# A batched momentum scan: half-array slot sums, extra slots in VectorE's sums, and the gradient history written by GpSimd

## The edit

- The partition sums `hh` use two matmuls, each with 64 columns of ones, one for each half of the output partitions; the sums `yy` use two matmuls, each with 64 rows of ones and of the moving data, into two banks.
- Three sums over slots on VectorE take one slot more. In it lie: for z the base (copied by ScalarE), for the output the part `pred - v`, for the gradient the first part. The separate additions go away.
- The output and its gradient are formed straight from `past_y` and `ysum`, two half-width instructions each; the buffer `rest` goes away.
- VectorE no longer writes the history `hist_dz`. GpSimd does (`keep`), one step later in its order, and also forms `slope_w`, the slope times the weight, with which VectorE gets the newest slot's part of z in one product.
- ScalarE's loop is unrolled. Lines outside the cuts declare buffers and semaphores and renumber waits.

```diff
-        hh = lambda g: ps[:, 2 + g, 0:GW]
-        yy = lambda g: ps[:, 2 + g, GW:3 * GW]
+        hh = lambda g: ps[:, 2 + 4 * g, :].rearrange("p (b x) -> p b x", x=4 * NC)[:, :, NC:2 * NC]
+        yy = lambda g: ps[:, 2 + 4 * g:4 + 4 * g, :].rearrange("p c (b x) -> p c b x", x=4 * NC)[:, :, :, 0:NC]
...
+                    def keep(g, t, i):
+                        d = dh2 if c >= 1 else dh
+                        pool.wait_ge(d_ready, 2 * t + g + 1)
+                        pool.wait_ge(pool_step, 6 * t + 3 * g + 3)
+                        P.tensor_tensor(h_at(hist_dz, g, c, i), quads(d[:, g, :]), quads(slope[:, g, :]), ALU.mult).then_inc(dz_ready, 1)
...
+                            if i:
+                                keep(g, t - 1, i - 1)
...
-                            ins.then_inc(halves_ready, 1)
-                            pool.wait_ge(halves_ready, 2 * t + g + 1)
+                            ins.then_inc(pool_step, 1)
+                            pool.wait_ge(pool_step, 6 * t + 3 * g + 1)
                             P.tensor_tensor(four(prod[:, g, :, :], n)[:, 0], four(prod[:, g, :, :], n)[:, 0], four(prod[:, g, :, :], n)[:, 1], ALU.add).then_inc(prod_ready, 1)
                             P.tensor_tensor(hg[:, g, :], h_now[:, g, 0, :], sg[:, g, :], ALU.mult)
                             P.tensor_tensor(hs[:, g, :], h_now[:, g, 0, :], sg[:, g, :], ALU.add).then_inc(pool_step, 1)
-                            pool.wait_ge(pool_step, 2 * t + g + 1)
-                            P.tensor_tensor(slope[:, g, :], hs[:, g, :], hg[:, g, :], ALU.subtract).then_inc(slope_ready, 1)
-                        if not last:
-                            pool.wait_ge(g_rows_in[1 - k], ((t + 1) // 2) * 16 + 16)
+                            pool.wait_ge(pool_step, 6 * t + 3 * g + 2)
+                            P.tensor_tensor(slope[:, g, :], hs[:, g, :], hg[:, g, :], ALU.subtract).then_inc(pool_step, 1)
+                            if not last:
+                                pool.wait_ge(g_rows_in[1 - k], ((t + 1) // 2) * 16 + 16)
+                                pool.wait_ge(pool_step, 6 * t + 3 * g + 3)
+                                weight = g_row[:, 1 - k, 2 * GW * g:2 * GW * (g + 1)].rearrange("p (b s) -> p b s", s=NC)[:, :, i:i + 1].rearrange("p (c b) s -> p c (b s)", c=2)
+                                P.tensor_tensor(quads(slope_w[:, g, :]), quads(slope[:, g, :]), bc(weight.unsqueeze(1), 128, 2, 2, QB), ALU.mult).then_inc(slope_ready, 1)
+                        if i and not last:
                             for g in range(2):
+                                pool.wait_ge(dz_ready, 2 * t + g - 1)
                                 P.tensor_tensor(four(z_prod[:, g, :, :], n), upto(hist_dz, g, c, n), over(g_row[:, 1 - k, 2 * GW * g:2 * GW * (g + 1)], n), ALU.mult).then_inc(zprod_ready, 1)
 
...
+                    for g in range(2):
+                        keep(g, (c + 1) * NC - 1, NC - 1)
...
+                                act.wait_ge(h_ready, 2 * t + g + 1)
+                                A(h_at(hist_h, g, c, slot), quads(h_now[:, g, 0, :]), ACT.Copy).then_inc(h_stored, 1)
+                                if slot < NC - 1:
+                                    A(slot_of(z_prod, g, slot), base_at(g, t + 1), ACT.Copy).then_inc(base_kept, 1)
...
-                                mm = MM(hh(g), cols[:, b2, :], prod[:, g, 0, b2 * GW:(b2 + 1) * GW], start=b2 == 0, stop=b2 == 1)
+                                mm = MM(hh(g)[b2 * DM:(b2 + 1) * DM], cols[:, b2, b2 * DM:(b2 + 1) * DM], prod[:, g, 0, b2 * GW:(b2 + 1) * GW].rearrange("p (b s) -> p b s", s=NC), start=True, stop=True)
...
-                                mm = MM(yy(g)[:, b2 * GW:(b2 + 1) * GW], rows_[:, b2, :], y_prod[:, g, :], start=True, stop=True)
+                                mm = MM(yy(g)[:, b2], rows_[b2 * DM:(b2 + 1) * DM, b2, :], y_prod[b2 * DM:(b2 + 1) * DM, g, :].rearrange("p (b s) -> p b s", s=NC), start=True, stop=True)
...
-                        dve.wait_ge(zprod_ready, 2 * (t - c - 1) + g + 1)
-                        n = max(t - c * NC - 1, 1)
-                        s.link(V.reduce_sum(zsum[:, g, :], z_prod[:, g, :, :].rearrange("p a (b s) -> p (a b) s", s=NC)[:, :, 0:n], AX.X))
-                        s.mark(V.tensor_tensor(quads(z_before[:, g, :]), quads(zsum[:, g, :]), base_at(g, t), ALU.add))
-
-                    def hidden(s, g, t, i, k, turn):
-
-                        dve.wait_ge(g_rows_in[k], turn * 16 + 16)
-                        weight = g_row[:, k, 2 * GW * g:2 * GW * (g + 1)].rearrange("p (b s) -> p b s", s=NC)[:, :, i:i + 1].rearrange("p (c b) s -> p c (b s)", c=2)
-                        s.link(V.tensor_tensor(quads(zsum[:, g, :]), h_at(hist_dz, g, c, i), bc(weight.unsqueeze(1), 128, 2, 2, QB), ALU.mult))
-                        V.tensor_tensor(z[:, g, :], z_before[:, g, :], zsum[:, g, :], ALU.add).then_inc(z_ready, 1)
+                        n = t - c * NC - 1
+                        if n:
+                            dve.wait_ge(zprod_ready, 2 * (t - 2 * c - 2) + g + 1)
+                        dve.wait_ge(base_kept, 2 * (t - c - 1) + g + 1)
+                        s.mark(V.reduce_sum(z_before[:, g, :], z_prod[:, g, :, :].rearrange("p a (b s) -> p (a b) s", s=NC)[:, :, 0:n + 1], AX.X))
...
-                            s.mark(V.scalar_tensor_tensor(off[:, g, :], cols_at(M["v_y"], g, t), -2.0 / DM, pred[:, g, :], ALU.mult, ALU.add))
+                            s.mark(V.scalar_tensor_tensor(y_prod[:, g, :].rearrange("p (b s) -> p b s", s=NC)[:, :, n:n + 1].rearrange("p b s -> p (b s)"), cols_at(M["v_y"], g, t), -2.0 / DM, pred[:, g, :], ALU.mult, ALU.add))
...
-                            s.mark(V.tensor_tensor(part(y_prod[:, g, :], n), part(hh(g), n), part(y_w[:, g, :], n), ALU.mult))
+                            s.mark(V.scalar_tensor_tensor(part(y_prod[:, g, :], n), hh(g)[:, :, 0:n], 2.0 / DM, part(y_w[:, g, :], n), ALU.mult, ALU.mult))
...
-                        s.link(V.reduce_sum(ysum[:, g, :], part(y_prod[:, g, :], max(t - c * NC, 1)), AX.X))
+                        s.link(V.reduce_sum(ysum[:, g, :], part(y_prod[:, g, :], n + 1), AX.X))
...
                         if c >= 1:
                             dve.wait_ge(past_y_done, 2 * (t - NC) + g + 1)
-                            for b2 in range(2):
-                                h = slice(b2 * DM, (b2 + 1) * DM)
-                                ins = V.scalar_tensor_tensor(rest[h, g, :], past_y(g)[h, b2 * QB:(b2 + 1) * QB], 2.0 / DM, off[h, g, :], ALU.mult, ALU.add)
-                        else:
-                            ins = V.tensor_copy(rest[:, g, :], off[:, g, :])
+                        for b2 in range(2):
+                            h, o = slice(b2 * DM, (b2 + 1) * DM), slice(b2 * QB, (b2 + 1) * QB)
+                            if c >= 1:
+                                V.scalar_tensor_tensor(dy_now[h, g, 0, o], past_y(g)[h, o], 2.0 / DM, ysum[h, g, :], ALU.mult, ALU.add)
+                            else:
+                                V.tensor_copy(dy_now[h, g, 0, o], ysum[h, g, :])
+                        for b2 in range(2):
+                            h, o = slice(b2 * DM, (b2 + 1) * DM), slice(b2 * QB, (b2 + 1) * QB)
+                            if c >= 1:
+                                ins = V.scalar_tensor_tensor(y_at(g, c, i)[h], past_y(g)[h, o], 2.0 / DM, ysum[h, g, :], ALU.mult, ALU.add)
+                            else:
+                                ins = V.tensor_copy(y_at(g, c, i)[h], ysum[h, g, :])
                         s.link(ins)
-                        for b2 in range(2):
-                            h = slice(b2 * DM, (b2 + 1) * DM)
-                            V.scalar_tensor_tensor(dy_now[h, g, 0, b2 * QB:(b2 + 1) * QB], ysum[h, g, :], 2.0 / DM, rest[h, g, :], ALU.mult, ALU.add)
-                        V.scalar_tensor_tensor(y_at(g, c, i), ysum[:, g, :], 2.0 / DM, rest[:, g, :], ALU.mult, ALU.add).then_inc(dy_ready, 1)
-                        dve.wait_ge(dy_ready, 2 * t + g + 1)
...
-                            V.tensor_tensor(quads(first_part[:, g, :]), quads(first_h(g)), bc(cf.unsqueeze(1), 128, 2, 2, QB), ALU.mult)
+                            V.tensor_tensor(slot_of(prod, g, max(t - c * NC, 1)), quads(first_h(g)), bc(cf.unsqueeze(1), 128, 2, 2, QB), ALU.mult)
...
-                        s.link(V.tensor_tensor(four(prod[:, g, :, :], n), upto(hist_h, g, c, n), over(yy(g), n), ALU.mult))
-                        s.link(V.reduce_sum(dh[:, g, :], prod[:, g, :, :].rearrange("p a (b s) -> p (a b) s", s=NC)[:, :, 0:n], AX.X))
-
-                    def add_first(s, g, t):
-                        s.mark(V.tensor_tensor(dh2[:, g, :], dh[:, g, :], first_part[:, g, :], ALU.add))
+                        s.link(V.tensor_tensor(four(prod[:, g, :, :], n), upto(hist_h, g, c, n), bc(yy(g)[:, :, :, 0:n].unsqueeze(1), 128, 2, 2, QB, n), ALU.mult))
+                        if t:
```

(79 more changed lines are left out.)

5 lines of the change are left out of this document (1 added, 4 removed).

## The computation

```python
def _mlp(params, z):
    W0, W1, P0, P1 = params
    h = jax.nn.silu(z @ W0 + z @ P0)
    return h @ W1 + h @ P1

def loss_fn(params, kk, vv):
    return jnp.mean((_mlp(params, kk) - vv) ** 2)

def step(carry, xs):                       # one time step; 96 of them, each needs the one before
    cp, cm = carry
    k_t, v_t, q_t, a_t, th_t, e_t = xs
    g = jax.vmap(jax.grad(loss_fn))(cp, k_t, v_t)
    s = lambda c: c[:, :, None]
    nm = jax.tree_util.tree_map(lambda m, gg: m * s(e_t) - s(th_t) * gg, cm, g)
    np_ = jax.tree_util.tree_map(lambda p, m: p * (1.0 - s(a_t)) + m, cp, nm)
    return (np_, nm), jax.vmap(_mlp, in_axes=(0, 0))(np_, q_t)
```

## Where the time went without the edit

| | before |
|---|---|
| time, median of 3 runs | 4332.21 us (4331.56 to 4334.5) |
| profiled execution, its time | 4328.41 us |
| profiled execution, its span | 4326.4 us |
| TensorE (PE) busy over the span | 3612.6 us, 84% |
| VectorE (DVE) busy | 2502.8 us, 58%, 8299 instructions |
| GpSimd (POOL) busy | 735.1 us, 17%, 1900 instructions |
| ScalarE (ACT) busy | 549.9 us, 13%, 1173 instructions |
| mean granted TensorE clock | 0.742 of full speed |

### Its profile

One profiled execution on the slowest core, in us unless ns is written; L12 is line 12 of the kernel. 1 busy time (PEld: TensorE's weight loads), 2 busy tenths in 40 slices (PEclk: granted clock), 3 DMA queues, 4 the chain that ended last, 5 costly groups with the idle time before them and its releaser, 6 DMA issues. The chain is left out here.

```text
span 4326.4 us, 115888 instructions
## 1 busy us (share of the span) xinstructions
PE 3612.6 (84%) x47916; PEld 2983.2 (69%) x47916; DVE 2502.8 (58%) x8299; ACT 549.9 (13%) x1173; POOL 735.1 (17%) x1900
## 2 busy tenths in 40 slices
PE   6999999999999997887645576888998878869497
PEld 5888887778897875454334465777987768857354
DVE  5554553164554632235478888787787887842412
ACT  0101102301001022112201100101000010001011
POOL 1000000000000000010004434343342333322121
PEclk9999999999999998697555555555555555556598
DMA  1110110000101000000021110101001000031111
GB/s 37 17 17 2 17 17 1 3 14 8 17 2 17 2 2 10 17 0 4 11 78 38 32 32 23 36 26 33 25 23 32 22 29 25 22 88 36 31 30 22
DMA packets 189809, 97.26 MB, mean 22 GB/s; under 512 B 139590, under 2 KB 172582, under 8 KB 188679
## 3 DMA queue, kind: packets, MB, share of 16 engines
q1 hardware_dynamic: 183574, 84.19, 8.3%
q10 hardware_dynamic: 4674, 7.38, 0.5%
q0 software_dynamic: 1280, 2.10, 0.2%
HBM read 76.10 MB, written 15.96 MB: 21 GB/s over the span
## 5 line engine op out<-in xcount | busy, mean ns | idle before, releaser
L358 PEld LDWEIGHTS im_acc<-im_cwt,im_chan 128*128 128x128 f32 x2048 | 275.8, 196 | 128.5 <-issue 121.2
L479 ACT ACTIVATE im_a<-im_acc 128x512 f32<-128x512 f32 x256 | 152.9, 597 | 1248.4 <-PE im_acc L358 1248.4
L456 DVE COPY im_chan<-im_ring 128x512 f32<-128x512 f32 x192 | 132.8, 692 | 300.3 <-PE im_ring L305 300.3
L355 PE MATMUL im_acc<-im_u,im_e 97*128 97x512 f32 x512 | 274.6, 618 | 25.6 <-DVE im_u L450 25.6
L204 POOL DMA_DIRECT2D image_rows<-im_ho x16 | 9.6, 603 | 1630.6 <-DVEq L470 1630.6
L358 PE MATMUL im_acc<-im_cwt,im_chan 128*128 128x128 f32 x2048 | 276.5, 279 | 0.0
L1652 PE MATMUL sc_ps<-H,sc_cols 128*128 128x128 f32 x768 | 231.4, 457 | 11.8 <-POOL H L1539 11.4
L258 PE MATMUL im_ring<-im_d,im_a 128*128 128x128 f32 (+1 forms) x2048 | 232.8, 275 | 1.6 <-DVE im_a L406 1.6
L258 PEld LDWEIGHTS im_ring<-im_d,im_a 128*128 128x128 f32 x2048 | 230.6, 192 | 3.2 <-DVE im_a L406 3.2
L1673 PE MATMUL sc_ps<-sc_y_prod,sc_rows 128*128 128x128 f32 x768 | 230.6, 456 | 0.0
L1536 POOL TENSOR_TENSOR H<-sc_hist_h,sc_h_now 128x16 f32<-128x16 f32 (+14 forms) x384 | 147.7, 404 | 462.8 <-DVE sc_h_now L1759 366.9
(11 more groups left out here) (395 smaller groups left out, 7362.5 us busy)
## 6 DMA issues: line engine op xcount, KB each, us to landing
sc_g_row<-mem_g_rows_dram SPq DMA_DIRECT2D x96, 256.0 KB, 3.5
im_wbd<-in_c_mix_dram SPq DMA_DIRECT2D x32, 400.0 KB, 5.9
sc_w_row<-mem_w_rows_dram SPq DMA_DIRECT2D x192, 64.0 KB, 2.5
sw_g_all<-sw_gates SPq DMA_DIRECT2D x8, 768.0 KB
mem_hist_h_dram<-sc_hist_h ACTq DMA_DIRECT2D x6, 512.0 KB, 3.0
mem_hist_dz_dram<-sc_hist_dz ACTq DMA_DIRECT2D x6, 512.0 KB, 3.7
mo_hist_dz<-mem_hist_dz_dram SPq DMA_DIRECT2D x8, 384.0 KB, 6.4
mo_hist_h<-mem_hist_h_dram SPq DMA_DIRECT2D x8, 384.0 KB, 6.6
```

What stands on the lines that cost most here:

```text
L355: MM(acc[:, p % 2, :], e2[0:97, :], u[:, p, :, :].rearrange("p o w -> p (o w)"), start=True, stop=True, skip_group_check=True)
L358: mm = MM(acc[:, p % 2, m:512:4], chan[:, p % 2, m * 128:(m + 1) * 128], cwt[:, bass.ds(l, 1), :].rearrange("p a c -> p (a c)"), start=Fal ...
L479: nc.scalar.activation(a[:, g, :, :].rearrange("p c (w x) -> p (c w) x", x=32)[:, :, p * 4:p * 4 + 4], acc[:, p % 2, :].rearrange("p (c m) ...
```

## A guess before measuring

VectorE's fixed order was taken to bound the scan (84.46 of 100 us busy). Removing 155 us, less 15 for wider sums and 20 for overlap, gave 120; 15 from the freed pair made 4197 us, range 4130 to 4270.

## On the chip

The kernel now needs 3.2% less time.

| | before | after |
|---|---|---|
| time, median of 3 runs | 4332.21 us (4331.56 to 4334.5) | 4187.34 us (4184.7 to 4196.19) |
| ratio, 95% interval | | 0.9675 (0.9652 to 0.9698) |
| profiled execution, its time | 4328.41 us | 4187.34 us |
| scan, first to last sigmoid | 2271.4 to 3820.5: 1549.1 us | 2280.5 to 3694.6: 1414.1 us |
| VectorE busy in the scan | 1268.8 us, 6002 instructions | 1146.4 us, 5283 |

The kernel is 3.25% faster, 145 us by the medians. Of the 140.8 us between the two profiled spans, 135.0 lie in the scan, which runs from the first sigmoid at L1586 (L1604 after the change) to the last. The rest lies before and after it, in code that the change doesn't touch: 9 us more before, 15 us less behind, where the granted clock was 0.72 of full speed in the kernel before and 0.74 in this one.

The account below looks back on a forecast made before the run.

Parts of the forecast that it names:

- the additions of the base and of the first part: In the scan, taken off VectorE: 0.214 us and 0.191 us saved for each of 192 pairs of group and time step.
- three wider sums: VectorE's three sums in the scan read one slot more, an estimated cost of 15 us.
- The output with four small instructions for five: At the end of the output in the scan, one VectorE instruction fewer, 0.16 to 0.19 us each.
- The gradient's product into the history: In the scan, moved from VectorE to GpSimd: 0.215 us saved for each of 192 pairs.
- A gain of 15 us: The output gradient's pair (L1809), formed straight from PSUM, should no longer be held by GpSimd's product: 15 us won.
- its successors may be: Instructions after the output gradient's pair may be held instead, because GpSimd's product starts later; no separate size given.
- Nothing counted: Matmuls on halves of the array shorten TensorE's part, which VectorE rarely waits for: no gain counted.
- The discount of 20 us for overlapping durations: Neighbouring VectorE instructions overlap a little, so some 20 us of the removed durations were never there to win.
- the main term: Instructions taken out of VectorE's fixed order in the scan come back almost whole: 0.8 us a pair, 155 us in all.
- the sum of 135 us: The whole foreseen gain: 120 us net from VectorE's order and 15 us from the freed pair.
- The feared way to a slower kernel: GpSimd's four extra products precede the product the next sum awaits and hold VectorE: 230 us lost, 4405 us; slower 0.08.

## Afterwards

### Why the prediction was right, and where its terms were off

The prediction of 4197 us, in a range of 4130 to 4270, held: 4187.34 us were measured. The main cause of the gain is the one that it named: instructions taken out of VectorE's order. VectorE works through one fixed order and is busy for 82% of the scan (the 96 time steps), and the change took 122.4 us of its busy time out (1268.8 to 1146.4), while the scan got 135.0 us shorter (1549.1 to 1414.1). With the additions of the base and of the first part put back alone, the kernel took 4249.48 us, 64 us more by the ratios, and VectorE's busy time and the scan grew by the same 60 to 63 us. That is the largest part of the gain. TensorE's busy time fell by about as much as VectorE's, 132 us, but it is not the cause of most of the gain: with the half-array sums alone the kernel before took 4308.15 us, a gain of 20 us, and without them the changed kernel still took only 4214.16 us.

Term by term:

- The additions of the base and of the first part, 0.214 and 0.191 us for each of the 192 pairs of group and time step, 78 us in all, less an estimated 15 us for three wider sums: 63 us foreseen. With these two additions put back, 60 us of scan and 64 us of time were measured, and by their rows the three wider sums cost 14 us. Right.
- The output with four small instructions for five, about 0.19 us a pair or 36 us: right; with the buffer `rest` put back the kernel took 4222.08 us, 32 us more. (Only 160 of the 192 pairs have the fifth instruction, which makes it 30 us.)
- The gradient's product into the history (`hist_dz`) taken from VectorE, 0.215 us a pair, 41 us: put to the wrong edit. With the product back on VectorE and all else as changed, the kernel took 4205.14 us, 16 us more and not clear of the interval, the scan 11.7 us more. The next product doesn't depend on this one and started 0.13 us behind it, though its row says 0.23; and GpSimd's copy of it starts from the same signal as VectorE's next product and holds that, 251 ns against 193 ns. What the prediction gave no term is the cut dependence: z is formed from `slope_w` and no longer reads the history. Over 150 pairs the mean way from the start of the addition of the past to the start of z shrank from 0.81 to 0.65 us by that, and only to 0.59 us by moving the write. Together this is 0.22 us a pair, the size of the foreseen term, and that is luck. `slope_w` was not undone alone, so its share (an estimated 29 us from these means) is not shown by a run.
- A gain of 15 us because the two instructions that form the gradient of the output are no longer held by GpSimd: wrong. They were freed (254 to 162 ns for one, 35 us in all), but the next instructions with two SBUF operands took the hold over: two went from 199 and 197 ns to 264 and 276, a third from 224 to 239, 31 us in all. The prediction named this ("its successors may be") and still counted a gain. With GpSimd's product of the gradient history cut to one slot the kernel took 4153.02 us, so holds and waits worth some 34 us are still there.
- "Nothing counted" for the sums on halves of the array, as VectorE rarely waits for TensorE: wrong by 15 to 27 us. VectorE did wait, 36.0 us for `past_y` (TensorE's part of the output from earlier chunks) and 34.1 us for the gradient scores in the scan of before. Shorter sums let TensorE come to both earlier: with the half-array sums alone in the kernel before the two waits shrank by 15.5 us and the scan by 14.9; with full-array sums in the changed kernel they grew by 23.0 us and the scan by 24.9.
- The discount of 20 us for overlapping durations is borne out at one place: the product into the history, put back, has a row of 0.23 us and moved the next instruction by 0.13, which is 19 us for 192 pairs. Elsewhere no run prices it.

So the main term was right, and the total came so close by luck: one gain too many, one too few and one put to the wrong edit nearly cancelled, and the sum of 135 us met the 145 us measured (141 by the ratio). Put back one at a time, the half-array sums, the history's product, the output's form and the two additions cost 24.9, 11.7, 30.0 and 60.4 us of scan, 127.0 together, of the 135.0 won. The 8 us left don't price `slope_w`, since the parts aren't independent: the half-array sums are worth 14.9 us of scan on the kernel before and 24.9 us on the changed one, where VectorE comes to its waits sooner. The third slot (the part `pred - v`) and ScalarE's unrolled loop weren't undone either.

The feared way to a slower kernel, GpSimd's extra products all before the product that the next sum waits for, did occur in order but cost little: VectorE waited for that product 5.9 us in 7 places of the whole scan.

### What to carry to other kernels

On an engine that is nearly full in one stretch, an instruction removed can return about its row's duration, or much less. Two additions of about 0.2 us, some 190 times each, which waited for the sum just in front of them, came back as 60 of 75 us, the wider sums paid. The product into the history, for which the next instruction no longer waited, is 41 us by its row and came back as 12. When two engines' busy times fall by the same amount, only putting back one at a time shows which counts, and the engine that isn't full is worth what the full one waits for it, which here grew (14.9 to 24.9 us) as the full one's own order got shorter. An instruction freed from a hold by GpSimd frees little if the next one also reads two SBUF operands (35 us gone, 31 us back): look at the whole run of instructions that fall into GpSimd's product, and price the hold by shortening that product.

### What the runs showed of the hardware

- A pair of f32 matmuls of 128 moving columns, at a granted clock of 0.50, took 1.20 us on the full array (four records, the first line, of the kernel before), 0.70 us as two of 128 rows by 64 columns and 0.80 us as two of 64 rows by 128 columns (of the changed kernel):

```profile
2909.30 1.20 PE L1652 MATMUL sc_ps<-H,sc_cols 128*128 128x128 f32 x4
```

```profile
2786.38 0.70 PE L1672 MATMUL sc_ps<-H,sc_cols 128*64 128x128 f32 x4
...
2787.75 0.80 PE L1693 MATMUL sc_ps<-sc_y_prod,sc_rows 64*128 64x128 f32 x4
```

The Trainium skill, page "TensorEngine Tiling (Array Packing)", section "Theoretical Speedup", gives up to 2 times for two halves; here it was 1.7 and 1.5.

- A VectorE instruction with two SBUF operands that met GpSimd's product of the gradient history was held until the product that ran when it started had ended (one of 0.18 us took 1.11), and not through the next product, though that began some 0.04 us before that end. Of two such products in the kernel before, the first with the instruction that it held, and then the second:

```profile
2912.80 1.00 POOL L1547 TENSOR_TENSOR H<-sc_hist_dz,sc_g_row 128x384 f32<-128x384 f32 x1
...
2913.16 0.65 DVE L1809 SCALAR_TENSOR_TENSOR sc_dy_now<-sc_ysum,sc_rest 64x8 f32<-64x8 f32 x1
```

```profile
2913.76 0.99 POOL L1547 TENSOR_TENSOR H<-sc_hist_dz,sc_g_row 128x384 f32<-128x384 f32 x1
```

The instruction ends at 2913.81 us, with the first product (2913.80). The one behind it, of the same line, then ran from 2913.83 to 2914.77, held by the second product. Instructions with one PSUM operand (162 and 170 ns), and the sum for z, which has one operand (412 ns, and 413 with the product cut short), ran at their usual length beside these products.

- A VectorE product of 128x32 f32 that didn't need the result before it started 0.11 us behind it (2773.28 to 2773.39, with the history written by VectorE); one that did need it started 0.24 us behind it (2905.81 to 2906.05, in the kernel before). Both instructions in front have rows of 0.20 to 0.22 us.
